# Laying the first product of a quarter along both halves of the second product

### What does this kernel compute?

```python
def act_quant(x):
    scale = 127.0 / jnp.clip(jnp.max(jnp.abs(x), axis=-1, keepdims=True), 1e-05)
    return jnp.clip(jnp.round(x * scale), -128, 127) / scale
...
    h = bit_linear(x, w1)                      # 1024 -> 4096, the first product
    h = depthwise_conv1d(h.transpose(0, 2, 1), conv_w, conv_b)   # 3 taps along the sequence
    h = h.transpose(0, 2, 1)
    h = jax.nn.silu(h)
    return bit_linear(h, w2)                   # 4096 -> 1024, the second product
...
    x = x + 0.5 * _L0_ffn_ref(_layernorm(x, axis=-1), ...)
    x = x + _L0_attn_ref(_layernorm(x, axis=-1), ...)
    x = x + 0.5 * _L0_ffn_ref(_layernorm(x, axis=-1), ...)
```

### What does the change do?

In the stages `s` = 2 and `s` = 3 of both feed-forwards, the items 2 to 31 of the first product are placed beside the first 46 of the 64 items of the second product, and not beside the first 32. The eviction of the first half moves to the chunk whose place is item 32. `chain_tp` and `chain_bc` follow the items 56 and 59 of the 64 (before: 42 and 45). Four pairs and not eight are quantized at the end of these stages, and the others in the next one (in stage 4 the pairs 4 to 15, before 8 to 15). The loads, transposes and stores of the DMA queue are placed along the same 64 items.

```diff
+    def spread(f, s):
+        return s <= 3 and s != 1
+
+    def w1_start(s):
+        return 6 if s == 1 else 2
+
+    def w1_place(s, hc):
+        n = 32 - w1_start(s)
+        return (hc - w1_start(s)) * 46 // n
+
+    def w1_at(s, idx):
+        return [hc for hc in range(w1_start(s), 32) if w1_place(s, hc) == idx]
+
+    def half_at(s):
+        return min(hc for hc in range(w1_start(s), 32)
+                   if w1_place(s, hc) >= 32)
+
+    def q_tail(f, s):
+        return 4 if spread(f, s) else 8
+
     def q_upto(f, s, hc):
         if s == 1:
             return 0 if hc < 3 else min(10, hc - 2, 3 + (hc - 3) // 2)
-        return min(10, 8 + max(0, (hc + 2) // 3)) if hc >= 0 else 8
+        t = q_tail(f, s - 1)
+        return min(10, t + max(0, (hc + 1) // 2)) if hc >= 0 else t
...
+            for idx in range(64) if spread(f, s) else ():
+                for hc in w1_at(s, idx):
+                    if hc % 2 == 1 and hc // 2 + 4 < 16:
+                        w1_load(sp, f, s, hc // 2 + 4)
+                if idx % 4 == 3 and 16 * P + idx // 4 + 4 < 64 * f + 64:
+                    w2_load(16 * P + idx // 4 + 4)
+                if s < 3 and idx in (33, 38, 42, 47):
+                    ln_turn(sp, f, s + 1, (33, 38, 42, 47).index(idx))
...
+                if idx == 37:
+                    out_store(p, 0)
...
+                if idx == 50 and s < 3:
+                    for g in range(4):
+                        w1_load(sp, f, s + 1, g)
+            if spread(f, s):
+                continue
...
+            for idx in range(64) if spread(f, s) else ():
+                if idx == 32:
+                    for tt in range(4):
+                        for hc in range(4):
+                            w2_mm(p, 1, hc, tt)
+                elif idx < 32 or idx > 35:
+                    w2_item(p, idx // 32, idx % 32)
+                for hc in w1_at(s, idx):
+                    w1_item(s, hc)
+                if idx == 56:
+                    chain_tp(s)
+                if idx == 59:
+                    chain_bc(s)
+            if spread(f, s):
+                continue
...
-                    if hc == 31:
+                    if hc == (half_at(s) if spread(f, s) else 31):
                         evict(p, 0)
...
-                for hp in range(8):
+                for hp in range(q_tail(f, s)):
                     quant(s, hp)
             else:
-                for hp in range(8, 16):
+                for hp in range(q_tail(f, 3), 16):
                     quant(p, hp)
...
-                for hp in range(8):
+                for hp in range(q_tail(f, s)):
                     cast(s, hp)
...
-                for hp in range(8, 16):
+                for hp in range(q_tail(f, 3), 16):
                     cast(p, hp)
```

More of the change, by code:

```diff
@@ L497, in ffn_sp @@
             if s <= 3 and not gen:
-                for hc in range(1, lead, 2):
+                for hc in range(1, w1_start(s) if spread(f, s) else lead, 2):
                     w1_load(sp, f, s, hc // 2 + 4)
@@ L512, in ffn_sp @@
                     res_load(0, (h - 16) // 4)
+            for idx in range(64) if spread(f, s) else ():
[6 more added lines that the diff above has]
+                    ln_turn(sp, f, s + 1, (33, 38, 42, 47).index(idx))
+                if f == 0 and s == 3 and idx in (6, 12, 18, 24):
+                    a_load(sp, 0, idx // 6 - 1)
+                if idx == 37:
+                    out_store(p, 0)
+                if f == 0 and s == 3 and idx == 63:
+                    res_load(3, 0)
+                    res_load(3, 1)
+                if idx == 50 and s < 3:
[3 more added lines that the diff above has]
+                continue
             for k in () if gen else range(32):
```

### Where does the old version spend its time?

The page is one execution under the profiler, slowest core; times in us unless marked ns, Lnnn a source line. Parts: engine busy times, 40 slices in busy tenths (PEclk is TensorE's granted clock), DMA queues, the critical chain, the costliest instruction groups (busy, mean ns, idle before and its releaser), DMA issues.

```text
span 2858.8 us, 38516 instructions; the slowest of 8 cores (2829.2 to 2858.8 us)
## 1 busy us (share of the span) xinstructions
PE 2449.6 (86%) x10996; PEld 1056.3 (37%) x10996; DVE 1852.5 (65%) x2753; ACT 1653.6 (58%) x2072; POOL 593.8 (21%) x364
## 2 busy tenths in 40 slices
PE   0567889997799999999998687658989999998998
PEld 0222334443333444444443232323434444443443
DVE  3589948775297777877777514678787733444445
ACT  3986838555225666666666564767585532444441
POOL 1005151505100100100000141216516013011111
PEclk9866779998899999999999898889999999999999
DMA  9556762538401202101103312641526475223233
GB/s 301 146 166 195 228 155 82 162 100 198 86 1 26 36 9 34 34 9 35 27 8 112 75 22 73 157 129 56 173 63 179 106 210 80 47 47 79 52 81 89
DMA packets 260568, 276.50 MB, mean 97 GB/s; under 512 B 173264, under 2 KB 176720, under 8 KB 260368
## 3 DMA queue, kind: packets, MB, share of 16 engines
q1 hardware_dynamic: 230000, 249.84, 31.6%
q0 software_dynamic: 29616, 23.87, 5.5%
q10 hardware_dynamic: 752, 0.33, 0.1%
HBM read 204.45 MB, written 39.98 MB: 85 GB/s over the span
## 4 chain that ended last, share of the span: by engine, by line
PE 57%; DVE 14%; DMA 10%; issue 10%; ACT 6%; SPq 2%; POOL 1%; DVEq 0%; ACTq 0%; POOLq 0%
PE fb L654 9%; PE aups L1777 8%; PE apps L1831 7%; PE asps L1815 7%; PE lb L2557 6%; PE fb L608 6%; PE ajps L1750 3%; PE lb L2579 3%; DVE fbig L867 3%; DVE amx L1929 2%; PE lb L2507 2%; PE asps L1796 2%; DMA fbig<-w1h 2%; DVE facc L885 1%; DVE fy L962 1%
## 5 line engine op out<-in xcount | busy, mean ns | idle before, releaser
L1929 DVE TENSOR_REDUCE amx<-aups 128x1 f32<-128x512 f32 x1024 | 659.9, 686 | 184.6 <-PE aups L1777 180.0
L2047 ACT ACTIVATE aet<-asps 128x1024 bf16<-128x1024 f32 x512 | 523.4, 1024 | 270.6 <-PE asps L1815 268.8
L608 PE MATMUL fb<-fxsc,fw1r 128*128 128x512 bf16 x2048 | 551.1, 414 | 74.0 <-DVE fbig L871 43.9
L654 PE MATMUL fb<-fbig 128*128 128x512 fp8e4 x2048 | 505.5, 396 | 55.9 <-DVE axta L984 16.4
L1777 PE MATMUL aups<-ahd 128*128 128x512 bf16 x1024 | 355.8, 380 | 46.8 <-DVE amx L1929 19.0
L608 PEld LDWEIGHTS fb<-fxsc,fw1r 128*128 128x128 fp8e4 x2048 | 210.2, 105 | 361.5 <-issue 213.2
L654 PEld LDWEIGHTS fb<-fbig 128*128 128x128 bf16 x2048 | 206.0, 101 | 322.9 <-issue 128.9
L1831 PE MATMUL apps<-aet,avt 128*65 128x512 bf16 x1024 | 305.4, 379 | 4.3 <-ACT axta L2061 2.5
L1815 PE MATMUL asps<-ahd 128*128 128x512 bf16 x1024 | 305.0, 381 | 0.8 <-ACT avt L2038 0.8
L867 DVE SCALAR_TENSOR_TENSOR fbig<-fb,cw2sb,fbig 128x511 f32<-128x511 f32 x256 | 190.7, 745 | 112.2 <-ACT fbig L1203 111.6
L1203 ACT ACTIVATE fbig<-fb,cbsb,cw2sb 128x512 f32<-128x512 f32 x256 | 196.9, 769 | 112.5 <-PE fb L608 99.3
(11 more groups left out here) (265 smaller groups left out, 2718.9 us busy)
## 6 DMA issues: line engine op xcount, KB each, us to landing
fw2f<-w2h SPq DMA_DIRECT2D x64, 512.0 KB, 5.8
fbig<-wq SPq DMA_DIRECT2D x120, 256.0 KB, 3.4
fw1r<-wq SPq DMA_DIRECT2D x112, 256.0 KB, 3.6
fbig<-w1h SPq DMA_DIRECT2D x32, 512.0 KB, 12.8
fxt<-x SPq DMA_DIRECT2D x16, 512.0 KB, 9.1
ahd<-aqkb SPq DMA_DIRECT2D x32, 256.0 KB, 4.6
fbig<-xbd SPq DMA_DIRECT2D x8, 1024.0 KB, 8.6
out<-lx SPq DMA_DIRECT2D x16, 512.0 KB, 3.7
```

The lines of the kernel that those rows point to most:

```text
L608: m = pe.matmul(ps[:, :], sl[:, o + dc * 128:o + (dc + 1) * 128], xr[:, dc * 512:(dc + 1) * 512], start=(dc == 0), stop=(dc == DC - 1))
L654: m = pe.matmul(FB.bank[4 + tt][:, :], FB.xi2[:, hc * 512 + tt * 128: hc * 512 + (tt + 1) * 128], FB.w2r[H % 4][:, (hc % 4) * 512: (hc % 4 ...
L1929: dve.tensor_reduce(AB.mx[t % 2][:, c:c + 1], AB.ups[hh][:, :], axis=AX.X, op=ALU.max).then_inc(S.p1_v, 1)
L2047: act.activation(AB.et[g % 3][:, :], AB.sps[g % 2][:, :], AF.Exp, scale=0.125).then_inc(S.ex_a, 1)
```

### How fast was the old version?

| what | value |
|---|---|
| time, median of 3 runs | 2856.72 us (2854.12 to 2857.39) |
| the profiled execution's time | 2860.37 us |
| its span on the slowest core | 2858.8 us |
| PE (TensorE) busy | 2449.6 us, 86% |
| DVE (VectorE) busy | 1852.5 us, 65% |
| ACT (ScalarE) busy | 1653.6 us, 58% |
| POOL (GpSimd) busy | 593.8 us, 21% |
| first product, L608, busy / idle before | 551.1 us / 74.0 us |
| second product, L654, busy / idle before | 505.5 us / 55.9 us |

### What was predicted before the run?

TensorE was taken to pace the kernel where the change acts, full in quarter 3, with ScalarE and VectorE pacing quarter 2's first half. 15 + 5 - 13 = 7 us more gave 2864 us, range 2846 to 2876.

### Did it help?

Change in run time: +0.85%.

The changed kernel is slower: the ratio to the kernel before is 1.0085 (95% interval 1.0056 to 1.0114), about 24 us. The executions counted took 2877.86 and 2879.25 us.

A forecast was written before the change was run, and what follows sets the result against it.

The forecast's parts named there:

- 13 us won in quarter 2: First half of quarter 2, both feed-forwards: spreading lowers TensorE's demand so ScalarE and VectorE catch up; 6 to 7 us each.
- 15 us lost around the end of the first feed-forward: End of quarter 3 into quarter 4: later broadcast, 12 us against TensorE, delays quantization; eviction wait and longer rest included, 15 us.
- 5 us around that of the second: Second feed-forward's end: last eviction behind four products of 1.24 us, 3 us; with the half's eviction 5 us lost.
- Quarter 2 wins because VectorE and ScalarE can catch up: Quarter 2's first half: one first-product item per 3.05 us, not 2.59, lets them catch up; 6 to 7 us won each.
- The row of the first feed-forward that showed 17 us to be won: Profile row for quarter 2's first half: matmuls worth 83 us took 100 us, some 17 us lost to idling and lower clock.
- Stage 4 starts 12 us later against TensorE: End of quarter 3: broadcast 12 us later against TensorE, four second-product items behind it, not 18; quarter 4's second half moves.
- some 2 us more of waiting for the half's eviction: Part of the first feed-forward's 15 us loss: some 2 us for the half's eviction, without its covering item, and the longer rest.
- Nothing else was charged to quarter 3, which was full: Quarter 3: TensorE busy 79.00 of 79.00 us; losses were priced only at its end and for the half's eviction.
- the row that was used: Profile row behind the end of the second feed-forward: each of the four products ahead of the last eviction takes 1.24 us.

### Why was the prediction right about the sign and wrong about the size?

The sum forecast was 13 us won in quarter 2, 15 us lost around the end of the first feed-forward and 5 us around that of the second, 7 us slower. Measured were 7 to 10 us won in stage 2, 23 us lost inside stage 3 and 17 us lost in stage 4 (the stages are `s` of the code, the first product of quarter `s` beside the second of the quarter before); some 30 us by the traces, 24 by the measured times, with an interval from 16 to 33. That the sign came out is no luck, since the largest loss forecast, at the end, is there; the middle and the start of stage 3 were hardly priced.

**Main cause.** Laying the first product along both halves takes away what kept TensorE busy while VectorE empties the second product's banks, and it puts the broadcast of the scales four items before a stage's end, where 18 had been. In stage 3 TensorE then waits 3.7 us in the middle and 2.8 us at the start, each time with 3.5 to 4 us at half the clock behind it: 11.3 and 11.5 us lost in the two feed-forwards, in a stage that took 111.8 us. Stage 4 loses another 12.1 and 5.1 us to the late broadcast. Laying three first-product items under the half's eviction, and nothing else, brought stage 3 from 123.1 to 117.6 us, and the kernel from 1.0085 to 1.0007 of the time before; more than half of that gain comes from stage 2, where the kernel before waits at this place too. Laying the first product over 40 items and not 46, with the broadcast six items earlier, took the wait at the start away: stage 3 fell to 115.7 us, and the loss of stage 4 in the first feed-forward from 12.1 to 3.5 us. Spread in stage 3 alone the kernel was as slow as with the whole change (1.0098); spread in stage 2 alone it was even (1.0012).

**Quarter 2 wins because VectorE and ScalarE can catch up, 6 to 7 us each.** Right in kind, a little high: 3 to 5 us each. The row of the first feed-forward that showed 17 us to be won was partly a lower clock on that core (0.79 granted from 408 to 450 us, 0.92 to 0.96 on cores 0 to 3). And the wait for the half's eviction grew in stage 2 as well, from 4.57 to 6.47 us on the profiled core. With the half covered, and stage 2 alone spread, that stage was 15 us shorter in each feed-forward; of these some 6 to 7 us, by estimate, are the wait that the kernel before had too.

**Stage 4 starts 12 us later against TensorE, and in the first feed-forward all of that is lost.** Right. From the broadcast to stage 4's second half it took 62.2 us before and 62.2 us after, and the broadcast came 12.1 us later against the stage's end. In the second feed-forward 5.1 us were lost, where 3 had been forecast for the end and 5 with the half's eviction.

**"some 2 us more of waiting for the half's eviction, which loses its covering item".** This is the first step that failed, by its size. The kernel before waited 0.26 us there in stage 3, and had 1.73 us of a first-product item behind the half's end for cover; the sum took about the cover's length for the loss. But VectorE had also the last item's taps and maximum to do first, 2.7 us; before, three second-product items (2.6 us) stood ahead of the half's end to cover that, and the change left one. And the half clock behind the wait was not priced at all. TensorE waited 3.7 us, and it cost 5.4 to 5.8 us in each stage 3.

**Nothing else was charged to quarter 3, which was full.** This is the second step that failed. The prediction saw the last eviction stand behind four products at the end of the second feed-forward, but did not price the same place at the end of stage 2, where two first-product items of 1.73 us cover it. They do not suffice: three of the four products take 2.05 us on average there, beside GpSimd, and not 1.24 us as in the row that was used. TensorE waited 2.8 us, and with the half clock that cost 5.6 to 6.3 us in each stage 3. Moving the eviction ahead of two of the four products did not help (1.0129, stage 3 at 124.5 us), since then the casts came late; an earlier broadcast did.

### What carries over to other kernels?

When work is moved off a stretch, ask what it covered there: an accumulator that is emptied between two halves needs other work on TensorE for the emptying and for all that the emptying engine has queued ahead of it. A wait of 2.8 or 3.7 us on TensorE cost here nearly 2 us more at half the clock, so in this kernel short waits in a full stage are to be priced at half again or more. And where a chain (maximum, broadcast, quantization) feeds the next stage, its distance from the stage's end is itself the cover: here an earlier start won what another order could not.

### What did the runs show of the hardware that was not expected?

Three quantizations on VectorE took 6.15 us while GpSimd's operations of 2.34 and 4.35 us began beside them, 2.05 us each on average; at the end of stage 3 of the kernel before, where GpSimd has none, two took 2.36 us, 1.18 us each. The Trainium skill, page "SBUF — State Buffer", section "SBUF: two separate sides", says that VectorE with two SBUF inputs and a GpSimd operation that reads SBUF hold a shared pair of ports by turns, each for a whole instruction. The trace agrees: the first of the three began at 526.25 us and ScalarE's cast of it at 529.44, so it took some 3.1 us, as if it had stood still until GpSimd's first operation ended at 528.21; but no run here took GpSimd's operations away.

In the covered stage 3, and in the stage 3 of the kernel before, the granted clock stayed at 1.00 from 545 to 610 us of the span on all eight cores, with TensorE busy nearly throughout; in stage 3 of the change it fell only behind the two waits, and was 1.00 from 541 to 601 us and from 609.4 to 640.
